# In the expert stages VectorE weighs a whole 128x512 output into SBUF, and GpSimd adds it to the residual

### What is the reference?

```python
# x: (4, 1024, 128) float32, so 4096 tokens of 128 features
x = x + attn_a(layernorm(x))
x = x + ffn(layernorm(x))          # stage fa
x = x + attn_b(layernorm(x))
x = x + ffn(layernorm(x))          # stage fb

def ffn(x_flat):                   # 8 experts, the best 2 of each token
    logits = x_flat @ router_w.T
    top, idx = top_k(logits, 2)
    probs = softmax(top)
    hidden = square(relu(einsum('nc,ecd->ned', x_flat, w1_all)))
    out_all = einsum('ned,edc->nec', hidden, w2_all)
    return sum(take(out_all, idx) * probs[:, :, None], axis=1)
```

### Which lines change?

VectorE makes one instruction per expert in place of four: it multiplies the 128x512 psY by the weights, broadcast over the features, into a new SBUF tile `scaled_y` with two slots. GpSimd adds that tile to X, eight additions per chunk. TensorE may refill a psY bank once VectorE has multiplied it (`weighed`). GpSimd's two passes for the next chunk now stand in its program behind the addition of expert 2.

```diff
+        SY = 2
+        scaled_y = sb("scaled_y", [P, SY, CHUNK], F32)
+        weighed = sem("weighed")
 ...
         def _(pool):
+            pool.sem_inc(added, SY)
             def steps(i, k):
-                if follows(i, k):
-                    centre(pool, i, k + 1)
-                    scale(pool, i, k + 1, False)
-                elif next_norm is not None:
-                    next_centre(pool, 0, 0)
-                    next_scale(pool, 0, 0, False)
+                x = X[:, bass.ds(i * (2 * CHUNK) + k * CHUNK, CHUNK)]
+                for e in range(E):
+                    n = E * k + e
+                    pool.wait_ge(weighed, i * (2 * E) + (n + 1 + YS))
+                    pool.wait_ge(added, i * (2 * E) + (n + SY))
+                    apart(pool, passed)
+                    pool.tensor_tensor(x, x, scaled_y[:, n % SY, :], ALU.add).then_inc(added, 1)
+                    if e == 2 and follows(i, k):
+                        centre(pool, i, k + 1)
+                        scale(pool, i, k + 1, False)
+                    elif e == 2 and next_norm is not None:
+                        next_centre(pool, 0, 0)
+                        next_scale(pool, 0, 0, False)
 ...
         def _(dve):
-            dve.sem_inc(added, CT * YS)
+            dve.sem_inc(weighed, YS)
 ...
-                    dve.wait_ge(added, i * (2 * E * CT) + (n * CT + CT * YS))
-                    for u in range(CT):
-                        x = tile(X, i, k, u)
-                        dve.scalar_tensor_tensor(x, psY[:, e % YS, flat(u)], weight[:, k % 2, u, e:e + 1], x,
-                                                 ALU.mult, ALU.add).then_inc(added, 1)
+                    dve.wait_ge(added, i * (2 * E) + (n + 1))
+                    dve.tensor_tensor(scaled_y[:, n % SY, :].rearrange("p (u c) -> p u c", c=C),
+                                      psY[:, e % YS, :].rearrange("p (u c) -> p u c", c=C),
+                                      weight[:, k % 2, :, e:e + 1].broadcast_to([P, CT, C]),
+                                      ALU.mult).then_inc(weighed, 1)
 ...
             def outputs(i, n):
-                pe.wait_ge(added, i * (2 * E * CT) + (n * CT + CT))
+                pe.wait_ge(weighed, i * (2 * E) + (n + 1))
```

More of the change, by code:

```diff
@@ L511, in steps @@
                 def steps(i, k):
-                    sp.wait_ge(added, i * (2 * E * CT) + ((k + 1) * E * CT + CT * YS))
+                    sp.wait_ge(added, i * (2 * E) + ((k + 1) * E + SY))
                     out_dma(sp, i, k, out_stored)
@@ L627, in steps @@
                 elif next_norm is not None:
+                    dve.wait_ge(added, E + SY)
                     next_stats(dve, 0, 0)
```

### Where does the old version spend its time?

How to read it: one execution, slowest core, us unless ns; L and a number is a source line. 1 busy time by engine, 2 the same in 40 slices (tenths; PEclk the granted TensorE clock), 3 DMA queues, 4 the chain that set the end, 5 groups by cost and what they waited for, 6 DMA issues and landing times. The chain is left out here.

```text
span 1760.7 us, 36982 instructions
## 1 busy us (share of the span) xinstructions
PE 1628.9 (93%) x10112; PEld 678.3 (39%) x10112; DVE 1373.4 (78%) x3158; ACT 1161.3 (66%) x2360; POOL 307.5 (17%) x781
## 2 busy tenths in 40 slices
PE   6499999999999899866699999999999999998998
PEld 3234443444443377631132333233323333322666
DVE  6598887878887378876688888788888888861787
ACT  4427766767767777660177776677667776778776
POOL 5613332323333201150020000000000000000110
PEclk9789999999999999985599999999999999999999
DMA  6421211111110000087411212122212111100000
GB/s 192 123 67 31 57 31 47 41 39 50 31 54 6 1 1 0 1 117 121 83 16 24 26 26 27 29 29 29 29 31 28 24 25 22 19 2 1 13 18 18
DMA packets 94840, 67.48 MB, mean 38 GB/s; under 512 B 59012, under 2 KB 81668, under 8 KB 92036
## 3 DMA queue, kind: packets, MB, share of 16 engines
q1 hardware_dynamic: 94640, 65.09, 18.8%
HBM read 47.50 MB, written 17.56 MB: 37 GB/s over the span
## 5 line engine op out<-in xcount | busy, mean ns | idle before, releaser
L1078 DVE TENSOR_REDUCE ab_maxima<-ab_psA 128x1 f32<-128x512 f32 x1024 | 640.4, 683 | 116.8 <-PE ab_psA L1137 115.5
L1046 ACT ACTIVATE ab_weights<-ab_psB 128x512 f32<-128x512 f32 x1024 | 537.1, 605 | 273.0 <-PE ab_psB L1179 269.1
L1046 ACT ACTIVATE aa_weights<-aa_psB 128x512 f32<-128x512 f32 (+3 forms) x768 | 329.3, 497 | 174.4 <-PE aa_psB L1179 171.1
L1078 DVE TENSOR_REDUCE aa_maxima<-aa_psA 128x1 f32<-128x512 f32 (+3 forms) x608 | 368.2, 656 | 90.0 <-PE aa_psA L1140 52.5
L1137 PE MATMUL ab_psA<-K,Q 96*128 96x512 bf16 x1024 | 407.5, 399 | 23.6 <-DMA K<-k_parts_b 22.3
L1179 PE MATMUL ab_psB<-Q,K 99*128 99x512 bf16 x1024 | 383.6, 384 | 20.8 <-DMA Q<-max_rows_dram 16.0
L1199 PE MATMUL ab_psO<-ab_weights,ab_values 128*9 128x512 f32 x2048 | 269.5, 596 | 2.7 <-ACT ab_out_T L1030 1.3
L1137 PE MATMUL aa_psA<-K,Q 96*128 96x512 bf16 (+3 forms) x768 | 239.5, 339 | 22.8 <-DMA K<-k_parts_a 20.1
L1179 PE MATMUL aa_psB<-Q,K 99*128 99x512 bf16 (+3 forms) x768 | 222.0, 331 | 5.9 <-issue 5.5
L1179 PEld LDWEIGHTS ab_psB<-Q,K 99*128 99x128 bf16 x1024 | 98.7, 98 | 321.8 <-ACT ab_weights L1046 214.4
L997 POOL TENSOR_SCALAR_AFFINE_SELECT aa_weights<-aa_weights 128x128 f32<-128x128 f32 x512 | 144.1, 292 | 304.0 <-ACT aa_weights L1046 296.3
(11 more groups left out here) (146 smaller groups left out, 1442.2 us busy)
## 6 DMA issues: line engine op xcount, KB each, us to landing
Q<-q_parts_a SPq DMA_DIRECT2D x48, 192.0 KB
K<-k_parts_a SPq DMA_DIRECT2D x48, 192.0 KB
Q<-q_parts_b SPq DMA_DIRECT2D x144, 64.0 KB
K<-k_parts_b SPq DMA_DIRECT2D x144, 64.0 KB
q_parts_a<-qk_split SPq DMA_DIRECT2D x24, 128.0 KB, 2.3
k_parts_a<-qk_split SPq DMA_DIRECT2D x24, 128.0 KB, 2.3
q_parts_b<-qk_split SPq DMA_DIRECT2D x24, 128.0 KB, 2.7
k_parts_b<-qk_split SPq DMA_DIRECT2D x24, 128.0 KB, 3.1
```

Source lines behind the costliest of these rows:

```text
L1046: act.activation(weights[:, unit % (QUAD * WEIGHT_GROUPS), 0:n], psB[:, unit % SCORE_SLOTS, 0:n], ACT.Exp, scale=SCALE).then_inc(exp_done, 1)
L1078: dve.tensor_reduce(maxima[:, s].rearrange("p (j t) h -> p j t h", t=KB)[:, j:j + heads, qt, half:half + 1], bank[:, 0:heads * n].rearrang ...
```

### What were the times without the change?

| | before |
|---|---|
| time, median of 3 | 1767.02 us |
| span of the profiled execution | 1760.7 us |
| own time of the profiled execution | not on record for this run |
| TensorE / VectorE / ScalarE / GpSimd busy | 93% / 78% / 66% / 17% |
| stage fa, first to last start of the additions to X | 610.5 to 737.3 us |
| stage fb, the same | 1630.8 to 1756.8 us |
| additions to X on VectorE in one stage | 256, 72.0 us busy |
| GpSimd's passes over a chunk in fa (mean off; by the inverse deviation) | 1042 ns; 1040 ns |
| wait of the transposes for GpSimd's second pass | fa 0.6 us in 3 waits, fb 0.7 us in 3 |

### Did it help?

Change in run time: +3.3%.

The changed kernel takes 1825.73 us, the median of four runs (1822.55 to 1827.97), against 1765.89 us for the kernel before in the same comparison. The ratio is 1.0333, with a 95% interval of 1.0305 to 1.0362: it is slower by some 60 us.

The account below looks back on a forecast made before the run. The prediction took TensorE to bound the expert stages. Twelve waits for GpSimd's late passes (22 to 29 us) plus some 0.7 us at each stage's end summed to 23 to 31 us more: 1794 us, range 1782 to 1803.

Parts of the forecast that it names:

- TensorE bounds the stages, and VectorE's saved time is worth little: Expert stages: TensorE busy 29.36 of 30 us in fa, VectorE 24.73, so VectorE's saving gains little by itself.
- The prices of one instruction: Per expert: VectorE's four instructions, 1.13 us, become one product of about 0.68; GpSimd gets an addition of 1.04 to 1.26.
- The wait per chunk, 1.8 to 2.4 us: Transposes start 1.8 to 2.4 us later than before, as GpSimd's two passes stand behind the additions of experts 0 to 2.
- the chain: From expert 0's product: three additions 3.1 to 3.8 us, two passes 2.1, hand-overs some 0.3; chunk ready at 668.0 to 668.7.
- Twelve waits, none in the first chunk: Chunk 0's transposes should not wait and the last chunk has none: 6 waits a stage, 12 in all, 22 to 29 us.
- That a wait costs only its own length: TensorE's 12 waits before transposes were summed as 22 to 29 us from their 1.8 to 2.4 us each.
- The end of each stage, 0.7 us: Each stage's end adds some 0.7 us: a product and an addition, 1.7 to 1.9 us, replace 1.13 us.
- The way to the other side, 1761 us: TensorE's short waits put on VectorE shrink, GpSimd's passes come early enough: near 1761 us; faster by over 0.2%: chance 0.07.

### Why was the prediction right in its direction and wrong in its size?

The prediction was 1794 us (1782 to 1803), slower by 23 to 31 us; measured were 1825.73 us, some 60 us slower. The main cause of the measured outcome is that GpSimd's two passes for the next chunk now stand behind three additions, so that TensorE waits for them before its transposes, 36.5 us in 14 waits, and its clock drops to half after most of them, which cost some 19 us more (16 us between the transposes and 3 us at the ends of the stages). Putting the passes first again, with every addition still on GpSimd, brought the kernel to 1774.73 us; making the passes late in the old kernel, with no addition moved, made it lose 40.7 us (1804.90 against 1764.22).

- **TensorE bounds the stages, and VectorE's saved time is worth little: right.** VectorE lost 53 us of busy time and the kernel gained nothing from it. With the passes put first again, chunks took 16.05 to 16.9 us against 16.3 before.
- **The prices of one instruction: right.** 0.69 us for the product (0.68 forecast) and 1.27 us for the addition (1.04 to 1.26). The Trainium skill, "GPSIMD Engine Reference", section 3.1, says that a two-input `tensor_tensor` on GpSimd reads its two operands in turn, at about 2.6 cycles an element; an estimate from that, at the 1.2 GHz it uses, is 1.1 us for 512 elements, apart from what an instruction costs to start. The trace agrees for the addition with two full operands, 1.27 us; the passes, whose second operand is one value per token, are below that estimate with 1.04 us.
- **The wait per chunk, 1.8 to 2.4 us: mis-sized.** It was 2.8 to 3.3 us in the twelve full chunks. Where expert 0's product starts was right: 4.5 us before TensorE is ready for the transposes, in the forecast and in the trace. From there the chain was forecast at 6.2 to 6.9 us and took 7.6: the first addition began 1.14 us after the start of the product, 0.4 us later than forecast, and each following one 0.18 us after the end of the one before it, where the forecast had 0.3 us for all hand-overs. The forecast's own terms give 1.7 us and not 1.8 at the lower end (668.0 less 666.3), and 30 us and not 31 for the upper end of its sum.
- **Twelve waits, none in the first chunk: nearly.** The first chunk waited too, 0.58 us in each stage.
- **That a wait costs only its own length: this is the step that failed.** The sum had no term for the clock. The granted clock was 0.50, the 1.2 GHz level, for some 2.7 us of the work behind a wait, and the interval between transposes grew by 4.3 us on the mean for 2.9 us of waiting. When the wait was filled with useless matmuls that kept TensorE busy, the chain on GpSimd unchanged, the clock stayed up and the kernel took 1809.67 us, 45.5 us over the kernel before in place of 59.8. In the profiled executions the clock is 16.5 us over the chunks and 2.7 us at the ends of the stages. It was not the only miss: 1809.67 us, with the clock kept up, is still above the 1803 us that the forecast allowed, by the waits and the ends that were sized too small. The Trainium skill, "TensorE: Matmul & The Clock Gate", section "HAM oscillation", describes a matmul kernel in which a wait for a DMA before every tile makes every tile start at the low clock, so that the cost is paid again each time; the trace agrees, though the wait here is for GpSimd, with 0.50 after the waits and intervals lengthened by it behind nine waits of ten.
- **The end of each stage, 0.7 us: mis-sized.** It is 4.7 us in fa and 3.0 us in fb. The forecast priced the last expert alone, one product and one addition for four instructions. But the last chunk's additions come every 1.43 us and start late, so a queue of them is left when TensorE has finished: in fa its last psY ends at 766.4 us and the last addition at 771.8. In fa GpSimd's two passes for the projection that follows (762.6 to 764.8) stand in that queue as well. With the useless matmuls that kept the clock up, 5.0 us of the 7.7 stayed; with the passes put first again, 8.7.
- **The way to the other side, 1761 us, did not happen.** The short waits ahead of psY's weight loads that the trace before put on VectorE (16.1 us in fa, beside 6.5 for ScalarE and 13.8 for nothing visible) stayed: 22.6 us for ScalarE and 18.4 for nothing visible after. In the 30 us of stage fa that the forecast looked at, TensorE's matmuls were busy for 29.36 us before the change, so there was little to win from these waits.

The terms then are, in the profiled execution: 35.3 us of waits in full chunks (22 to 29 forecast), 16 us of clock there (none forecast), 7.7 us at the ends (1.4 forecast; 2.7 of the 7.7 are the clock), and 2.6 us in the first intervals.

### What carries over to other kernels?

When work moves to an engine with much idle time, ask first what that engine already does for the busiest one, and when it is due: GpSimd was 17% busy, but its two short passes were due the moment TensorE asked for them. Put such work ahead of the new work, and price the chain in its program order, with a hand-over for each link. Even with the passes first the move did not pay here (1774.73 us against 1764.22), as VectorE was not what the stages waited for. And a new wait on TensorE, repeated in every chunk, is to be priced with the clock behind it: here 4.3 us on the mean for 2.9 us of waiting.

### What did the runs show that was not expected?

- Waits of similar length did not always bring the clock down. Judged by the length of the interval behind each, over the changed kernel, the one with the passes behind expert 1 and the old kernel with late passes, it fell after one of ten waits of 1.3 to 1.9 us, after seven of ten of 2.0 to 2.4 us, and after nine of ten of 2.8 to 3.3 us; the tenth was a wait of 3.02 us in stage fb of the changed kernel (next interval 19.07 us). How long it stayed down behind a wait varied as well: some 2.7 us in most chunks of the changed kernel, once 9 us. What decides between them was not tested.
- The fall can come behind the wait. In the old kernel with late passes, transposes after a wait of 2.25 us took 0.79 us, and the window over them and the work behind them, 4.0 us long, had a mean granted clock of 0.57.
- Three useless matmuls per chunk, 2.6 us of TensorE's time, made the changed kernel 14 us faster.
- An instruction on VectorE can be held up by one on GpSimd. In the changed kernel VectorE's subtraction of 128x4 values in the choice of experts takes 0.85 us in seven chunks of stage fa, and ends each time within 0.03 us of the end of the GpSimd addition beside it; in the one chunk without an addition beside it, and in all eight before the change, it takes 0.17 us:

```profile
666.46 1.27 POOL L535 TENSOR_TENSOR X<-X,fa_scaled_y 128x512 f32 x1 [1.38 <-DVE fa_scaled_y L653]
...
666.91 0.85 DVE L608 TENSOR_TENSOR fa_gap<-fa_top 128x4 f32<-128x4 f32 x1
```

  In the kernel before it was another small product of VectorE that was held so, beside GpSimd's first pass (0.78 to 0.81 us in six chunks, 0.17 in two), so this is no part of the 60 us as far as the rows show. The large product out of PSUM is not held: it takes 0.69 us beside an addition as well.
